# One program block for attention and feed-forward: where x is normalised and where the first feed-forward operands are prepared

## The chip, the cores and the metric

One Trainium2 chip, one core. The metric is the device time of one execution in microseconds (us). The engines are TensorE (PE, and PEld for its weight loads), VectorE (DVE), ScalarE (ACT), GpSimd (POOL) and the queue that issues DMAs (SP).

## The reference

One transformer layer over x of shape 2 x 1024 x 512, in float32:

```python
x = x + layernorm(attention(layernorm(x)))
x = x + layernorm(ffn(layernorm(x)))
```

The attention has 32 query heads on 8 key heads of width 128. Half of its output is a gated linear attention (softmaxed q and k, a state that decays by a gate made from k), half a sliding-window softmax attention in blocks of 64 positions with rope. The sum is rounded to bfloat16 and goes through `Wo`. The feed-forward part is `silu(x W1) * (x W2)`, then `W3`, with 1376 hidden units. Its three weights first go through a simulated NF4 quantisation: for each block of 64 numbers, divide by the largest magnitude, take the nearest of 16 levels, multiply back.

## The kernel before

**Precision.** Every large product is made from float16 pairs: an operand is held as a high and a low half (`xh`, `xl`, `wh`, `wl`), and three matmuls per chunk (high by high, high by low, low by high) stand for one. Making a pair takes a copy to float16 on ScalarE (the high part) and a subtraction on VectorE or GpSimd (the low part).

**Attention.** The rows form 16 tiles of 128. There are 128 turns: for each of the 8 key heads, 16 tiles. A turn `t` is `Tile(i, p)` with `i` from 0 to 31 and `p` from 0 to 3 (an iteration is four turns). It projects keys, values and queries of tile `t`, and at the same time carries on turns `t-1` (`l1`), `t-2` (`l2`) and `t-3` (`l3`), each at a later stage. Each engine has its own list of steps per turn, in a fixed order written out by hand; semaphores join them. Iteration 0 is written out, iterations 1 to 31 are a hardware loop (`Fori`), and three more turns drain the pipeline. TensorE's order:

```python
project_kv(t); decays_and_krT(l1); project_out(l3); gla_scores(l2); turn_q(l1)
inter_and_update(l2); probabilities(l2); scores(l1); project_q(t); qsT_and_ktT(l1); output(l2)
```

(`turn`, from line 949.) `project_out` adds a head's share of the `Wo` product to `rows` through VectorE's `add_out` (line 652). VectorE's order in a turn is `use_k`, `q_sums`, the end of the last quantised piece if `p` is 1 (`nf4_end`, line 691), `gla_k` (which makes `kt`, line 586), `merge`, `add_out`, `state`, `p_max`, `log_decay`, `low_decay`, quantising (`nf4_blocks` or `nf4`, lines 657 to 682), `p_sums`, `use_q` (maximum and rope of the queries), `gla_q` (which makes `qtT`, line 594).

**Weights inside the turns.** Each iteration also loads the next head's slice of the four attention weights (a "job") and splits it: ScalarE's `split_high` (lines 472 and 477), GpSimd's `split_low` (line 330). The last head's iterations load head 0 again. Each iteration quantises one piece of the feed-forward weights (128 x 512): ScalarE takes the absolute value (line 463), VectorE makes 15 steps (line 682), GpSimd adds them (line 342), and the piece goes to a scratch tensor `dequantised` in device memory.

**Before the turns.** VectorE first quantises the 128 columns that are left over (`nf4_rest`, lines 746 to 759). Then all 16 tiles of x get their statistics (line 767), are normalised on ScalarE (line 521), turned by TensorE through four banks (line 815) and split (lines 527 and 787), four tiles at a time; between the groups the four first weight jobs are split, the parts of `Wo` on GpSimd. TensorE waits for all 16 tiles before its first projection (line 879). GpSimd clears `rows` during turn 0 (line 360), which holds the output sum from then on.

**After the turns.** A second program block, with buffers of its own, does the feed-forward part. Weights come back from `dequantised` in blocks of 128 rows ("items"), are turned by TensorE (line 1136), and split (lines 1193 and 1261); x gets the residual addition and two normalisations (lines 1208, 1270, 1288, 1356) and is turned in the same way. Three weight items and four tiles come ahead of everything. Then there are four groups of 512 rows; a group has 11 hidden chunks of 128, and for each chunk 12 matmuls for the gate, 12 for the up part (line 1152), `silu` on ScalarE (line 1220), a product on VectorE (line 1302), a split, and 12 matmuls for the way down (`down`, line 1171). Group 0 has the remaining items between its matmuls; groups 1 to 3 are a loop.

Of the kernel before, what the change touches and what calls it, by code (L numbers as in the profile page):

```python
# [34 lines left out]
MASKED = -1e30  # L56
BLK = 64
NF4_COLS = 3 * FFN * HID // P
NF4_PIECE = 512
NF4_REST = NF4_COLS - STEPS * NF4_PIECE  # L60
# [27 lines left out]

def wait_tile(eng, sem, t, back=0):

    v = t.count() - back
    if isinstance(v, int) and v <= 0:
        return
    eng.wait_ge(sem, v)


def turns(eng, last_lag, turn):

    for p in range(STEP):
        turn(Tile(0, p))  # L100
    with eng.Fori(1, STEPS) as i:
        for p in range(STEP):
            turn(Tile(i, p))
    for p in range(last_lag):
        turn(Tile(STEPS, p))


def layer(nc, x, wq, wk, wv, wo, wf, cosc, sinc, winmask, causal, cumsum, identc, keepc, dq, out):
# [6 lines left out]
    wf_v = wf.rearrange("(p n) -> p n", p=P)  # L115
    dq_v = dq.rearrange("(p n) -> p n", p=P)
    wf_p = wf_v[:, 0:STEPS * NF4_PIECE].rearrange("p (i n) -> p i n", n=NF4_PIECE)
    dq_p = dq_v[:, 0:STEPS * NF4_PIECE].rearrange("p (i n) -> p i n", n=NF4_PIECE)

    with ExitStack() as whole:  # L120
        def sbw(name, shape, dt):
            return whole.enter_context(nc.sbuf_tensor(name, shape, dt))

        def sem(name):
            return whole.enter_context(nc.semaphore(name))

        xh = sbw("xh", [P, NC, TILES, P], F16)
        xl = sbw("xl", [P, NC, TILES, P], F16)
        rows = sbw("rows", [P, TILES, HID], F32)
        ident = sbw("ident", [P, P], F32)  # L130
        bank = [whole.enter_context(nc.psum_tensor(f"bank{j}", [P, 512], F32)) for j in range(8)]
        st = sbw("st", [P, TILES, 6], F32)
        mv = sbw("mv", [P, TILES, 2], F32)
        sd = sbw("sd", [P, TILES], F32)
        rs = sbw("rs", [P, TILES], F32)

        attention(nc, sem, bank, rows, xh, xl, ident, (st, mv, sd, rs), x_rows, wq_v, wk_v, wv_v, wo_v, wf_v, wf_p,
                  dq_v, dq_p, cosc, sinc, winmask, causal, cumsum, identc, keepc)
        ffn(nc, sem, bank, rows, xh, xl, ident, (st, mv, sd, rs), x_rows, out_rows, dq)


def attention(nc, sem, bank, rows, xh, xl, ident, stats, x_rows, wq_v, wk_v, wv_v, wo_v, wf_v, wf_p, dq_v, dq_p,
              cosc, sinc, winmask, causal, cumsum, identc, keepc):

    with ExitStack() as ctx:
        def sb(name, shape, dt=F32):
            return ctx.enter_context(nc.sbuf_tensor(name, shape, dt))


        xn = sb("xn", [P, STEP, HID])  # L150
        xshift = sb("xshift", [P, TILES])

        cos = sb("cos", [P, 2, STEP, P // 2])
        sin = sb("sin", [P, 2, STEP, 2, P // 2])
        win = sb("win", [P, 2, 512], BF16)
        identb = sb("identb", [P, P], BF16)
        cau = sb("cau", [P, 512], BF16)
        cum = sb("cum", [P, 130])
        cumh = sb("cumh", [P, 130], F16)
        keep = sb("keep", [P, 2])  # L160

        raw_qkv = sb("raw_qkv", [P, QW + KVW])
        raw_o = sb("raw_o", [P, HID])
        wh = sb("wh", [P, 8, WW], F16)
        wl = sb("wl", [P, 8, WW], F16)

        qc = sb("qc", [P, 2, 512])
        qs = sb("qs", [P, 2, 512])
# [6 lines left out]
        kc = sb("kc", [P, 2, P])  # L175
        ks = sb("ks", [P, 2, P])
        kabs = sb("kabs", [P, 2, P])
        gh = sb("gh", [P, 2, P], F16)
        gl = sb("gl", [P, 2, P], F16)
        ke = sb("ke", [P, 2, P])  # L180
# [4 lines left out]
        va = sb("va", [P, 4, P])  # L185
        vm = sb("vm", [P, 4, P])
# [13 lines left out]

        f_raw = sb("f_raw", [P, NF4_PIECE])
        f_abs = sb("f_abs", [P, NF4_PIECE])
        f_nrm = sb("f_nrm", [P, NF4_PIECE])
# [32 lines left out]
        acc = rows  # L236

        t_index = lambda t: t.i % (TILES // STEP)
        block = ctx.enter_context(nc.Block())

        @block.sync
        def _(sp):
# [1194 lines left out]
```

## Time and profile before

| what | value |
|---|---|
| median of 3 runs | 1970.0 us (1969.61 to 1970.91) |
| the profiled execution | 1971.56 us |
| its span, first to last instruction | 1969.8 us |
| mean granted TensorE clock | 0.985 |
| busy: TensorE / VectorE / ScalarE / GpSimd | 95% / 73% / 64% / 64% of the span |

The times of the runs are those of whole executions. The span is what the trace covers; the 1.8 us around it are in the time and not in the rows. Busy shares are averages over stages with different limits. A row of the timeline has start, duration, engine, line, operation, and in brackets how long the engine had been idle before it and what released it. A matmul's duration contains its way through the pipeline, so what matmuls cost is read from start to start.

### The profile page before, as it was taken

The page shows a single profiled execution, that of the slowest core. Times are in us where ns is not written, and L with a number is a line of the kernel's source. Part 1 is how long each engine was busy: PE and PEld are TensorE (multiplying, and loading weights), DVE is VectorE, ACT ScalarE, POOL GpSimd, SP SyncE. Part 2 cuts the span into 40 slices and gives each one's busy share as a digit, 9 for nine tenths or more (in the row PEclk, how much of TensorE's full clock was granted, in tenths as well). Part 3 has the DMA queues.
Part 4 walks back from the last instruction along what each step waited for, and adds up shares of the span by engine and source line. Part 5 has one row for each costly group of instructions (what it writes and reads, how often), then busy time and mean ns, then how long its engine had stood idle before and what let it go on. Part 6 is the DMA issues. An engine that isn't in the chain of part 4 may idle for free. (4 is left out here: it accounts for less than half of the span.)

```text
span 1969.8 us, 43595 instructions
## 1 busy us (share of the span) xinstructions
PE 1880.7 (95%) x11700; PEld 1259.0 (64%) x11700; DVE 1432.2 (73%) x3952; ACT 1252.7 (64%) x4898; POOL 1266.3 (64%) x1189
## 2 busy tenths in 40 slices
PE   2899999999999999999999999999999779999997
PEld 2577777677777777776777767777677545444443
DVE  7788888888888888888888888888888664302022
ACT  6577777777777777777777777777777555312121
POOL 4777777777777777777777777777777631212121
PEclk8999999999999999999999999999999989999999
DMA  5000000000000000100000000000000132000000
GB/s 181 28 31 24 24 24 24 29 29 24 24 24 24 24 24 24 32 24 24 24 24 29 24 24 24 24 29 29 24 24 24 68 116 80 23 0 22 0 21 21
DMA packets 47052, 63.87 MB, mean 32 GB/s; under 512 B 5232, under 2 KB 20080, under 8 KB 47024
## 3 DMA queue, kind: packets, MB, share of 16 engines
q1 hardware_dynamic: 47024, 63.52, 10.0%
q8 instruction: 14, 0.23, 0.0%
q14 instruction: 14, 0.11, 0.0%
HBM read 50.86 MB, written 12.65 MB: 32 GB/s over the span
## 5 line engine op out<-in xcount | busy, mean ns | idle before, releaser
L342 POOL TENSOR_TENSOR f_acc<-f_acc,f_s 128x512 f32<-128x512 f32 x416 | 530.8, 1276 | 26.1 <-POOL f_acc L342 0.5
L879 PE MATMUL bank<-wh,xh 128*128 (+1 forms) x1024 | 334.8, 327 | 6.0 <-POOL wl L330 4.2
L879 PE MATMUL bank<-wl,xh 128*128 (+1 forms) x1024 | 334.7, 327 | 0.0
L879 PE MATMUL bank<-wh,xl 128*128 (+1 forms) x1024 | 334.7, 327 | 0.0
L324 POOL TENSOR_TENSOR pr<-pr,rp 128x512 f32<-128x512 f32 x128 | 133.1, 1040 | 210.1 <-DVE rp L616 210.1
L1364 POOL TENSOR_TENSOR hl<-hf,hh 128x512 f16<-128x512 f32 (+1 forms) x44 | 50.8, 1154 | 288.3 <-ACT hh L1233 288.3
L682 DVE TENSOR_SCALAR f_s<-f_nrm 128x512 f32<-128x512 f32 x480 | 227.6, 533 | 4.4
L413 ACT ACTIVATE qe<-bank,nqm 128x128 f32<-128x128 f32 x512 | 180.8, 365 | 78.4 <-DVE qs L547 58.1
L441 ACT ACTIVATE pr<-bank,pmx 128x128 f32<-128x128 f32 x512 | 180.6, 366 | 39.0 <-DVE pmx L609 32.7
L868 PE MATMUL bank<-wh,oT 128*128 (+1 forms) x512 | 194.1, 379 | 2.5 <-ACT oT L482 2.5
L868 PE MATMUL bank<-wl,oT 128*128 (+1 forms) x512 | 194.0, 379 | 0.0
L432 ACT ACTIVATE qrT<-bank 128x512 f32<-128x512 f32 x128 | 76.4, 597 | 177.5 <-PE bank L839 177.5
L1302 DVE SCALAR_TENSOR_TENSOR hf<-bank,sg 128x512 f32<-128x512 f32 (+1 forms) x44 | 30.4, 690 | 218.2 <-PE bank L1152 206.6
L306 POOL TENSOR_TENSOR qc<-qc,qs 128x512 f32<-128x512 f32 x128 | 162.6, 1270 | 15.5 <-DVE qs L547 15.5
L879 PEld LDWEIGHTS bank<-wh,xl 128*128 (+1 forms) x1024 | 100.5, 98 | 66.8 <-issue 0.7
L879 PEld LDWEIGHTS bank<-wl,xh 128*128 (+1 forms) x1024 | 100.5, 98 | 66.5 <-issue 0.6
L609 DVE TENSOR_REDUCE pmx<-bank 128x4 f32<-128x512 f32 x128 | 88.1, 689 | 72.0 <-PE bank L907 72.0
L879 PEld LDWEIGHTS bank<-wh,xh 128*128 (+1 forms) x1024 | 100.8, 98 | 60.3 <-issue 7.4
L907 PEld LDWEIGHTS bank<-krT,qrT 128*128 128x128 f32 x1024 | 135.3, 193 | 4.8
L1152 PE MATMUL bank<-xh,w12h 128*128 (+3 forms) x352 | 135.0, 383 | 2.6 <-DVE xl L1259 1.4
L907 PE MATMUL bank<-krT,qrT 128*128 128x128 f32 x1024 | 135.8, 276 | 0.0
L855 PE MATMUL bank<-ktT,qtT 128*128 128x64 f32 (+1 forms) x1024 | 135.3, 275 | 0.0
(181 smaller groups left out, 5150.1 us busy)
## 6 DMA issues: line engine op xcount, KB each, us to landing
raw_qkv<-wq SPq DMA_DIRECT2D x36, 256.0 KB, 2.4
raw_o<-wo SPq DMA_DIRECT2D x36, 256.0 KB, 2.6
f_raw<-wf SPq DMA_DIRECT2D x33, 256.0 KB, 2.7
dequantised<-f_dq SPq DMA_DIRECT2D x32, 256.0 KB, 2.0
wt<-dequantised SPq DMA_DIRECT2D x31, 256.0 KB, 2.9
rows<-x SPq DMA_DIRECT2D x4, 1024.0 KB, 8.6
xr<-x SPq DMA_DIRECT2D x16, 256.0 KB, 4.4
out<-yo SPq DMA_DIRECT2D x16, 256.0 KB, 2.0
```

The source lines that it names most:

```text
L306: nc.gpsimd.tensor_tensor(qc[:, r, :], qc[:, r, :], qs[:, r, :], ALU.add).then_inc(s["qrope_p"], 1)
L324: nc.gpsimd.tensor_tensor(v, v, rp[:, r, :].unsqueeze(2).to_broadcast([P, GRP, P]), ALU.mult).then_inc(s["pn_p"], 1)
L342: nc.gpsimd.tensor_tensor(f_acc[:], f_acc[:], f_s[:, k % 8, :], ALU.add).then_inc(s["f_ad"], 1)
L413: last = nc.scalar.activation(qe[:, r, h * P:(h + 1) * P], PQ[:, h * P:(h + 1) * P], ACT.Exp, bias=nqm[:, r, h:h + 1], scale=1.0 / WSCALE, ...
L441: last = nc.scalar.activation(pr[:, r, j * P:(j + 1) * P], SC[:, j * P:(j + 1) * P], ACT.Exp, bias=pmx[:, r, j:j + 1], accum_out=psm[:, r, ...
L609: nc.vector.tensor_reduce(pmx[:, r, :], SC[:].rearrange("p (h n) -> p h n", h=GRP), AX.X, ALU.max, negate=True).then_inc(s["pmx_d"], 1)
L682: nc.vector.tensor_scalar(f_s[:, k % 8, :], f_nrm[:], float(BOUND[k]), float(DELTA[k]), ALU.is_gt, ALU.mult).then_inc(s["f_sd"], 1)
L855: last = nc.tensor.matmul(X1[:, j * P:j * P + keys], qtT[:, r, b, 2 * hp:2 * hp + 2, :].rearrange("p h n -> p (h n)"), ktT[:, r, 0:keys], ...
L868: last = nc.tensor.matmul(PW[:], oT[:, t.p % 2, h].rearrange("p b n -> p (b n)"), w[:, sl + h, QW + KVW:WW], start=(h == 0 and k == 0), st ...
L879: last = nc.tensor.matmul(dst, av, w[:, sl + c, lo:hi], start=(n == 0), stop=(n == 3 * NC - 1))
L907: last = nc.tensor.matmul(SC[:, j * P:(j + 1) * P], qrT[:, r, b, 2 * hp:2 * hp + 2, :].rearrange("p h n -> p (h n)"), keys, start=False, s ...
L1152: last = nc.tensor.matmul(dst[0:n, :], ww[:, d, off + c * P:off + c * P + n], x4, start=(k == 0), stop=(k == 3 * NC - 1))
```

## The change

- Both blocks become one program block with one hand-placed SBUF arena. Feed-forward buffers lie on attention buffers that are no longer used by then.
- Only the first four tiles of x are normalised and turned ahead of the turns. Tile `n + 2` is turned in turn `n` for turns 2 to 13, through the bank `PW` that `project_out` also uses; its normalisation is in the turn before. Statistics of tiles 4 to 7 come ahead of turn 0, those of the two later groups at the end of turns 2 and 6.
- The inverse deviation there is `exp(-0.5 ln(v))`, on the table that the turns use anyway. In the feed-forward part the first four tiles use this form too, the others keep root and reciprocal.
- The first four weight jobs are loaded to separate places and split in one step of 768 columns each; the `Wo` parts are split in turn 0, on ScalarE (high) and GpSimd (low).
- `rows` is not cleared (but for three tiles at turn 15): the first thirteen `add_out` copy in place of adding.
- The 128 left-over columns are spread over pieces 29 and 30, which are 576 wide. The absolute value moves into VectorE's maximum.
- Iterations 0 to 3 and 28 to 31 are written out, 4 to 27 are the loop. In the last four there are no weight reloads.
- In turns 115 to 124 the residual and both normalisations of the first four tiles are done, and eight early items are turned and split: gate and up weights of chunks 0 and 1, and tiles 0 to 3.
- The drain of the last turns is interleaved by hand with chunks 0 and 1 of group 0.

The core of the diff (many lines left out):

```diff
+PEEL = 4
+LATE = 28
...
 def turns(eng, turn):
+    for i in range(PEEL):
+        for p in range(STEP):
             turn(Tile(i, p))
+    with eng.Fori(PEEL, LATE) as i:
...
+    for i in range(LATE, STEPS):
...
 # queue of DMAs
+                if i == LATE:
+                    wait_tile(sp, s["wo_done"], Tile(LATE, 0).back(1))
+                    sp.wait_ge(s["f_out"], 16 * i)
+                    for t in range(STEP):
+                        load_residual(t)
+                    for n in range(4):
+                        load_ffn(n)
             store_piece(STEPS - 1)
+            wait_tile(sp, s["wo_done"], last_turn)
+            for t in range(STEP, 2 * STEP):
+                load_residual(t)
             sp.wait_ge(s["f_out"], 16 * STEPS)
+            for n in range(4, len(jobs)):
+                load_ffn(n)
...
 # ScalarE, in a turn
+                if n in (0, 3, 7):
+                    x_deviation({0: 1, 3: 2, 7: 3}[n])
+                if n is not None and 0 <= n - LAST - 4 < STEP:
+                    tile_deviation("att", n - LAST - 4)
+                if n is not None and 0 <= n - LAST - 7 < STEP:
+                    tile_deviation("new", n - LAST - 7)
+                k_exps(t)
+                if n == 0:
+                    for job in range(NC):
+                        split_high(0, job, 3)
...
 # ScalarE, after the turns
+            copy_o(l2)
+            copy_pa(l1)
+            silu(0, 0)
+            high_hidden(0, 0)
+            copy_o(l1)
+            silu(0, 1)
+            for item in alone:
+                high(item)
+            high_hidden(0, 1)
+            later_deviation("att")
+            for t in range(STEP, 2 * STEP):
+                normalise("att", t)
+            for c in range(2, FC):
+                for item in within[c][0:3]:
+                    high(item)
...
 # VectorE, in a turn
+                if x_tile_at(n):
+                    x_low(x_tile_at(n), PW)
+                if item_at(n):
+                    low(item_at(n))
+                if n is not None and 0 <= n - LAST - 3 < STEP:
+                    statistics("att", range(n - LAST - 3, n - LAST - 2))
+                if n is not None and 0 <= n - LAST - 4 < STEP:
+                    tile_shift("att", n - LAST - 4)
+                if n is not None and 0 <= n - LAST - 6 < STEP:
+                    statistics("new", range(n - LAST - 6, n - LAST - 5))
+                if n is not None and 0 <= n - LAST - 7 < STEP:
+                    tile_shift("new", n - LAST - 7)
                 if l1.real():
                     p_sums(l1)
...
+                if n in (2, 6):
+                    x_statistics({2: 2, 6: 3}[n])
+                if n in (0, 4, 8):
+                    x_shift({0: 1, 4: 2, 8: 3}[n])
...
 # VectorE, ahead of and after the turns
+            x_statistics(0)
+            first_low(0)
+            x_shift(0)
+            first_low(1)
+            for t in range(STEP):
+                x_low(t, x_bank[t])
+            first_low(2)
+            first_low(3)
...
+            add_out(l1)
+            statistics("att", later(1))
+            for item in alone:
+                low(item)
+            hidden(0, 1)
+            statistics("att", later(2))
+            statistics("att", later(3))
+            later_shift("att")
+            for c in range(2, FC):
+                for item in within[c]:
+                    low(item)
...
 # TensorE, in a turn and after the turns
+                if x_tile_at(n):
+                    if l3.real():
+                        wait_tile(pe, s["acc_d"], l3)
+                    turn_x(x_tile_at(n), PW)
+                if item_at(n):
+                    wait_tile(pe, s["acc_d"], l3)
+                    turn_item(item_at(n))
+                project_q(t)
...
+            probabilities(l2)
+            pe.wait_ge(r["low"], len(early))
+            wait_tile(pe, s["q_exp"], l1)
+            half_hidden(0, 0, "g", [])
+            scores(l1)
+            qsT_and_ktT(l1)
+            output(l2)
...
+            half_hidden(0, 0, "u", [])
+            project_out(l2)
+            gla_scores(l1)
+            inter_and_update(l1)
+            probabilities(l1)
+            half_hidden(0, 1, "g", [])
+            output(l1)
+            half_hidden(0, 1, "u", [])
+            project_out(l1)
+            for item in alone:
+                turn_item(item)
+            wait_tile(pe, s["acc_d"], l1)
+            down(0, 0)
+            for c in range(2, FC):
+                todo = list(within[c])
+                pe.wait_ge(r["low"], where[("u", c)] + 1)
+                half_hidden(0, c, "g", todo)
+                half_hidden(0, c, "u", todo)
+                down(0, c - 1)
```

`LAST` is 112, `n` the number of the turn, `alone` the items W3 chunk 0 and gate and up chunk 2 (items 8 to 10; items 11 to 13 belong to chunk 2 and are turned one after every three matmuls). An item may be turned only when the low part of the item two before it is done, as the two banks alternate. A gate chunk waits for `silu` of the chunk before, as there is one bank for it.

## Rows read from the trace of the kernel before

**Rows 1.** Windows by stage: length; busy time of PE, PEld, DVE, ACT, POOL; clock, DMA, GB/s.
```profile
0.00:48.50 48.50, 14.03 (x64) 12.79 (x65) 35.86 (x101) 31.20 (x62) 19.17 (x27) 0.82 0.55 184
48.50:1546.10 1497.60, 1478.17 (x9768) 1054.08 (x9769) 1266.21 (x3591) 1088.59 (x4612) 1154.49 (x1086) 1.00 0.08 25
1546.10:1700.60 154.50, 130.83 (x683) 74.68 (x682) 77.13 (x167) 78.14 (x140) 42.80 (x36) 0.92 0.27 84
1700.60:1969.80 269.20, 257.67 (x1189) 117.40 (x1187) 53.02 (x95) 54.76 (x84) 49.81 (x41) 0.99 0.04 16
```
**Rows 2.** Windows over one iteration: turns with p 0 and 1, then 2 and 3.
```profile
1407.00:1430.40 23.40, 23.10 (x153) 16.20 (x150) 21.57 (x62) 17.11 (x74) 16.76 (x18) 1.00 0.10 34
1430.40:1453.90 23.50, 23.50 (x163) 17.11 (x161) 18.27 (x53) 17.13 (x72) 19.46 (x18) 1.00 0.05 17
```
**Rows 3.** Timeline of TensorE in the first turns.
```profile
48.53 0.37 PE L879 MATMUL bank<-wh,xh 128*128 128x256 f16 x1 [4.22 <-POOL wl L330]
...
63.52 0.58 PE L899 MATMUL bank<-win,identb 128*128 128x512 bf16 x1 [0.78 <-ACT qrT L432]
...
86.44 0.66 PE L839 MATMUL bank<-ident,qc 128*128 128x128 f32 x4 [1.05 <-POOL qc L306]
```
**Rows 4.** Windows of 2 us at the start; GB/s is the last column.
```profile
2.00:4.00 2.00, 0.00 (x0) 0.00 (x0) 1.13 (x5) 0.02 (x1) 0.00 (x0) 1.00 0.86 188
...
14.00:16.00 2.00, 0.00 (x0) 0.00 (x0) 1.84 (x8) 0.09 (x1) 0.00 (x0) 1.00 1.04 388
```
**Rows 5.** VectorE: small instruction early and in the turns (min/median/max ns), statistics of four tiles.
```profile
3.38 0.16 DVE L749 SCALAR_TENSOR_TENSOR f_safe<-f_max 128x2 f32<-128x2 f32 x1
...
L661 DVE SCALAR_TENSOR_TENSOR f_safe<-f_max x32: 560/950/1270, 56.1 to 1508.9; 128x8 f32 x31, 128x8 f32<-128x8 f32 x1
...
1605.91 2.46 DVE L1270 BATCH_NORM_STATS2 new_st<-rows 128x6 f32<-128x512 f32 x4
...
1608.68 0.45 DVE L1277 TENSOR_SCALAR new_sd<-new_mv 128x4 f32<-128x4 f32 x1
```
**Rows 6.** Groups by line: count, busy us, mean ns, idle before.
```profile
L682 DVE TENSOR_SCALAR f_s<-f_nrm 128x512 f32<-128x512 f32 x480 | 227.6, 533 | 4.4
...
L472 ACT ACTIVATE raw_o<-raw_o 128x512 f32<-128x512 f32 x32 | 20.4, 638 | 0.0
...
L787 DVE TENSOR_TENSOR xl<-bank,xh 128x512 f16<-128x512 f32 x16 | 9.9, 679 | 5.8 <-ACT xh L527 5.7
```
**Rows 7.** Timeline of TensorE late in the loop; turn 124 begins at 1499.10.
```profile
1492.04 0.60 PE L839 MATMUL bank<-ident,qc 128*128 128x128 f32 x4
1492.48 1.02 PE L923 MATMUL bank<-qtT,sr 128*128 128x512 f32 x2
...
1498.67 0.59 PE L944 MATMUL bank<-pa,va 128*128 128x256 f32 x2
1499.10 0.27 PE L879 MATMUL bank<-wh,xh 128*128 x1
```
**Rows 8.** Timeline of TensorE between the last turn and group 0.
```profile
1568.69 0.66 PE L1136 MATMUL bank<-ident,wt 128*128 128x128 f32 x4 [3.58 <-DMA wt<-dequantised]
1570.45 1.97 PE L1136 MATMUL bank<-ident,wt 128*128 128x128 f32 x8 [1.10 <-DMA wt<-dequantised]
1579.54 3.68 PE L1136 MATMUL bank<-ident,xn 128*128 128x128 f32 x16 [7.12 <-ACT xn L1208]
...
1591.91 1.08 PE L1136 MATMUL bank<-ident,wt 128*128 128x128 f32 x4 [4.27 <-DVE w3l L1261]
```
**Rows 9.** Timeline of SP's queue and of ScalarE at the same place.
```profile
1566.13 1.30 SPq L1091 DMA_DIRECT2D wt<-dequantised  x3
1567.47 2.10 SPq L1083 DMA_DIRECT2D xr<-x  x4
...
1593.65 1.28 ACT L1220 ACT_TABLE_LOAD   x1
1594.95 0.60 ACT L1220 ACTIVATE sg<-bank 128x512 f32<-128x512 f32 x1
```

More of the change, by code:

```diff
@@ L241, in _, with rows_of, after @@
+        def rows_of(g, q):
+            return rows[:].rearrange("p (g q) n -> p g q n", q=STEP)[:, g, q, :]
+        def after(eng, sm, per, g, n):
+            v = g * per + n
+            if isinstance(v, int) and v <= 0:
+                return
+            eng.wait_ge(sm, v)
+        last_turn = Tile(STEPS - 1, STEP - 1)
+        block = whole.enter_context(nc.Block())
         @block.sync
@@ L299, in _ @@
+            group(0)
+            with sp.Fori(1, TILES // STEP) as g:
+                group(g)
+            for q in range(STEP):
+                sp.wait_ge(f_out[q], 16 * (TILES // STEP))
         @block.gpsimd
@@ L534, in _ @@
+            finish(0)
+            with act.Fori(1, TILES // STEP) as g:
+                for c in range(FC):
+                    silu(g, c)
+                    high_hidden(g, c)
+                finish(g)
         @block.vector
@@ new lines, in _ @@
+            hidden(0, 1)
[5 more added lines that the diff above has]
+                    low(item)
+                hidden(0, c)
+                if c <= TILES // STEP:
+                    statistics("new", later(c - 1))
+                if c == TURN_FROM:
+                    later_shift("new")
+            finish(0)
+            with dve.Fori(1, TILES // STEP) as g:
+                for c in range(FC):
+                    hidden(g, c)
+                finish(g)
@@ L946, in output, with turn_item @@
                 last.then_inc(s["o_done"], 1)
+            def turn_item(item):
+                n = where[item]
+                if item[0] == "x":
+                    pe.wait_ge(r["xn"], item[1] + 1)
+                else:
+                    k = jobs.index(item)
+                    pe.wait_ge(w_in[k % 4], 16 * (k // 4 + 1))
+                if n >= len(early) + 2:
+                    pe.wait_ge(r["low"], n - 1)
+                src, dst, _, _ = shown(item)
+                for c in range(NC):
+                    rows_in = src[c].shape[0]
+                    last = nc.tensor.transpose(dst[:, c, :], src[c], ident[0:rows_in, 0:rows_in])
+                last.then_inc(r["turned"], 1)
             def turn(t):
-                l1, l2, l3 = t.back(1), t.back(2), t.back(3)
-                if t.real():
-                    project_kv(t)
+                l1, l2, l3, n = t.back(1), t.back(2), t.back(3), number(t)
+                project_kv(t)
                 if l1.real():
```

1164 lines of the change are left out of this document (552 added, 612 removed).

## The prediction

> **What bounds the kernel now.** The page comes first, for the busy shares; they name no stage. The table of windows by stage splits the span into four [rows 1]. TensorE works 1880.7 of the 1969.8 us in them together, 95%, so only its idle time and its slow clock can be won back, and the rows say where they lie. Before the first projection, 48.5 us pass and TensorE works 14.0 of them. In the 1497.6 us of turns it works 1478.2. From the end of turn 127 to the second feed-forward group (called the join below) it works 130.8 of 154.5 at a mean clock of 0.92. The last 269.2 us hold three groups, which the change leaves alone; their 1189 matmuls in 257.7 us also give the price of one, 0.217 us. So the prize is some 34 us at the start and 24 us at the join, with what the clock loses. What could spoil it is the next engine: VectorE is busy for 21.6 of 23.4 us in the first two turns of an iteration, and for 18.3 of 23.5 in the last two [rows 2]. The change moves VectorE work into just such turns.
>
> **The start.** Before, TensorE's first projection starts at 48.53 us, behind all sixteen tiles and four weight jobs [rows 3]. After, it needs four tiles, four jobs and the constants. Transfers first: x's first quarter and the identity are 1.11 MB; at 188 GB/s in the first busy window and 388 in the last of the six after it [rows 4] they are in at 5.9 us, the four jobs (1.57 MB) at about 10, the constants (1.6 MB) at about 14.5, the second quarter at about 17. VectorE's statistics of four tiles take 3.2 us [rows 5] (9.1), `first_low(0)` with 768 columns 1.0 from 0.68 for 512 [rows 6] (10.1), the shift 0.2 (10.3). ScalarE needs 0.64 us for 512 columns [rows 6], so some 2.9 for four tiles (13.2), 1.8 for two `first_high` (15.0), 2.3 for the high parts (17.3). VectorE follows with the last low part (18.0), two `first_low` (20.0) and four casts (22.2). The first projection thus starts near 22.3: 26.2 us gained (24 if the transfers run a fifth slower, 28 if the casts overlap).
>
> The fill of the pipeline grows. From first projection to first scores it is 15.0 us now [rows 3]. Four splits of Wo, formerly on GpSimd, stand on ScalarE in turn 0 ahead of everything of turn 1: two passes of 0.64 each [rows 6], 5.1 us. Nothing is known of how much falls where ScalarE waited anyway (0 to 5.1); I take 1.9, because GpSimd's clearing of the rows, which held up the queries' rotation, goes. One later wait on GpSimd (1.05 us at 86.44) [rows 3] goes too: 1.0 gained.
>
> Twelve tiles are now turned inside turns 2 to 13. TensorE pays four transposes each, 0.44 us from start to start [rows 7]: 5.3 us. ScalarE's high part and normalisation (0.64 each) hide in its idle quarter (it works 17.1 of 23.4) [rows 2]; if not, 12 times 1.3. VectorE pays 0.68 per low part, 3.2 for each of two later statistics, and the shifts. A shift reads two SBUF operands. Such an instruction took 0.16 us before GpSimd started and 0.95 in the middle of the turns, 1.27 at most [rows 5]; I take 0.95, as GpSimd works there too. Statistics run at their usual speed beside GpSimd (2.46 for four) [rows 5].
>
> The Trainium skill, "SBUF — State Buffer", section "Who interferes with whom", says that a VectorE instruction with two SBUF inputs and a GpSimd instruction reading SBUF exclude each other for a whole instruction. That speaks against moving shifts into the turns: at a full wait of 1.27 us the eleven shifts cost 14.0 us of VectorE, by the median 10.4, by the quiet row 1.8. The trace agrees in direction.
>
> Of VectorE's extra work I count what exceeds its idle time. The two blocks of statistics come at the end of turns 2 and 6, ahead of next turn's keys: about 1.5 each after the slack of a loose pair. Shifts and low parts in tight pairs (1.8 idle, half of it latency) leave about 1.5. Sum 4.5 (0 to 9). The start: -26.2 + 1.9 - 1.0 + 5.3 + 4.5 = -15.5 us.
>
> **The turns between.** The absolute value leaves ScalarE (one pass over 512 columns per iteration, 0.64 [rows 6]), where there was room: nothing. Seven fewer loop iterations: at a loop's edge, before turn 124, the next matmul starts 0.43 us after the last pair, as anywhere [rows 7]: nothing. If straight-line code needed fetching it would show as gaps in the turns that are already written out; the waits shown there follow GpSimd and the copies of ScalarE [rows 3].
>
> **Turns 115 to 124.** TensorE turns eight early items, 3.5 us, moved from the join. VectorE gets eight low parts (5.5), eight statistics of 0.81 (6.5), eight shifts of 0.95 (7.6), and an eighth more quantising for two wide pieces (227.6 / 32 / 8 = 0.9 each) [rows 6]: 21.4 us. Pair by pair: turns 116 and 117 get 4.2 and have 1.3 of cover (0.4 TensorE, 0.9 idle): 2.9 left. Turns 118 and 119 get 6.6 and have about 4.9: 1.7. Turns 120 and 121 get 4.9 against 1.8: 3.1. The pieces leave 0.9. Sum 8.6; bounds 0 (all hidden) and 17.9 (none but TensorE's 3.5). ScalarE loses two passes of the useless weight reload per turn (0.4 to 0.64 each) and gets a high part, a normalisation and two small steps; with its idle quarter that is hidden, and without cover it would cost about 1 us in each of ten turns. GpSimd loses the low part of that reload and gets four residual additions: level. On SP's queue four residual and four weight loads go out once turn 111 is projected, into the place of four reloads per turn that are gone; they are wanted from turn 117 on, five turns later. Together +12.1 us.
>
> **The join.** TensorE's busy time falls by the eight items that it turned there on a slow clock or cold: 0.66 + 1.97 + 3.68 for seven [rows 8] and 0.44: 6.7, so 124.1. Its idle time is new. (1) Gate chunk 1 needs `silu(0, 0)`, which ScalarE has behind `copy_pa` of turn 127: copy 0.64, table load 1.28, silu 0.60 [rows 6, 9], 2.6 us. (2) The weights of `alone` are issued only after `wo_done` of the last turn, behind four residual loads: issues 2.10 + 0.43, landing 2.1 (from issue end to first transpose) [rows 8, 9], or 1 MB ahead of them at 388 GB/s; 6 us (4.6 to 7). (3) After `alone`, VectorE does `hidden(0, 1)` 0.7, statistics of two groups 6.4, the shift with ScalarE's root 1.0; ScalarE normalises four tiles 2.9, then splits item 11: 0.64, VectorE 0.68: 12.3 us. TensorE meanwhile has `down(0, 0)` 2.6 and 2.8 of chunk 2, and then item 13 waits for item 11: 6.9 us. (4) Small waits, 3 (0 to 6). Sum 18.5, so the join takes 142.6 against 154.5: -11.9. Slow clock: after the wait of 4.27 the transposes took 1.08 instead of 0.60 [rows 7, 8]; two long waits before and two after, so I count it equal.
>
> **Sum.** -15.5 + 12.1 - 11.9 = -15.3. The profiled execution took 1971.56 us and the median 1970.0, 1.6 less: 1971.6 - 15.3 - 1.6 = 1954.7, say 1955.
>
> **Rivals.** *VectorE's work is absorbed.* For it: the loose pairs hold 5.2 us of idle time. Against: the tight ones hold 1.8. Without the 4.5 and 8.6: 1955 - 13 = 1942. *The join has no long waits* (loads and statistics finish under TensorE's work): without (2) and (3), 1955 - 13 = 1942; against it stands the order of SP's and VectorE's queues. *The join is no better*, new waits costing the old 24: 1955 + 12 = 1967, hardly a change. *Slower:* VectorE becomes the bound of the peeled turns. Place: turns 0 to 13 and 115 to 124. Price: early 8.2 + 6.4 + 2.9 and late 21.4 = 38.9, all on the path, TensorE's 8.8 under it: -26.2 + 0.9 + 38.9 - 11.9 = +1.7, or 1972; with shifts at 1.27, 1975. It decides from where nine tenths of VectorE's extra work shows as TensorE's wait; the idle 5.2 per loose pair speaks against.
>
> **Chances.** Forecast 0.45 (own range 1947 to 1963); absorbed 0.22; smooth join 0.12; join no better 0.12; VectorE the bound 0.09. Fast cases reach to 1937 together, slow ones to 1968 with a tenth above. A change within 0.2% (3.9 us) is what a measurement of this kernel can't tell from none: faster takes the first three and a third of the fourth, 0.83; same the rest of it, 0.09; slower 0.08.
>
> **What would show it.** First projection matmul near 22 us, first scores some 17 us later. Turns 2 to 13 longer by 0.4 to 1 us, with waits for `kt` or `qtT` after turns 2 and 6. Turns 116 to 121 longest, VectorE without idle time there. TensorE idle 2 to 3 us before gate chunk 1, 5 to 7 before the first `alone` transpose (released by a DMA), about 7 inside chunk 2 (released by VectorE's low part). A first projection after 30 us, gaps in peeled turns that no semaphore explains, or a join above 150 us would make the prediction wrong.

## The result, and the profile after

The changed kernel takes 1960.44 us (median of 5 runs, 1958.39 to 1960.95) against 1970.01 for the kernel before (5 runs, 1969.61 to 1970.91). The ratio is 0.9951, 95% interval 0.9938 to 0.9964: faster by 9.6 us (0.5%, clear of the noise), where 15 were forecast. The profiled execution took 1959.31 us with a span of 1957.5, which is 12.3 less than the span before; 1.1 of the gap between 12.3 and 9.6 is that this execution lies below its own median, 1.6 that the one before lay above.

First the windows by stage, cut at the same events as [rows 1] (first projection, end of turn 127, second feed-forward group).
```profile
0.00:21.00 21.00, 3.50 (x17) 3.32 (x18) 11.06 (x25) 9.59 (x15) 0.73 (x5) 0.93 0.93 331
21.00:1543.70 1522.70, 1489.33 (x9847) 1062.36 (x9848) 1304.16 (x3671) 1096.17 (x4618) 1148.35 (x1073) 1.00 0.08 26
1543.70:1688.20 144.50, 125.87 (x650) 69.67 (x649) 65.20 (x138) 68.85 (x123) 37.00 (x32) 0.94 0.26 76
1688.20:1957.50 269.30, 257.63 (x1189) 117.46 (x1187) 52.99 (x95) 54.76 (x84) 49.82 (x41) 0.99 0.04 16
```
Beside [rows 1]: the start is 27.5 us shorter, the join 10.0, the last groups are the same, and the turns are 25.1 us longer: two thirds of what the ends win is given back there. To see in which turns, the time from each turn's first decay matmul to the next turn's was taken in both traces and subtracted (after less before, us):

| stretch | difference |
|---|---|
| to the decays of turn 1 | -27.6 |
| turns 1 to 17 | +10.3 (turn 1 +1.39, 3 +1.51, 7 +1.71, 8 +2.01, 16 +1.46) |
| turns 18 to 112 | 0.0, most turns 11.50 in both |
| turns 113 to 125 | +15.0 (116 +1.07, 117 +0.83, 118 +0.44, 119 +3.60, 120 +3.62, 121 +1.67, 122 +0.53, 123 +1.21, 124 +2.34, 125 -0.42) |
| turns 126, 127 and join | -10.0 |

TensorE at the start, timeline rows that answer to [rows 3]:
```profile
20.98 0.37 PE L1250 MATMUL bank<-wh,xh 128*128 128x256 f16 x1 [6.16 <-DVE cumh L1099]
...
35.66 1.11 PE L1205 MATMUL bank<-ident,qc 128*128 128x128 f32 x4 [5.78 <-POOL qc L451]
37.56 0.58 PE L1270 MATMUL bank<-win,identb 128*128 128x512 bf16 x1 [0.78 <-ACT qrT L594]
```
The last thing that the first projection waits for is a cast of VectorE's, as the prediction worked out. From there to the first scores it is 16.6 us.

TensorE's waits in turns 113 to 125, by what ended them (total us, times, longest); the first row is the kernel before, which has no other wait there.
```profile
PE bank L926 <- DVE kt L586: 1.1, 4, 0.3
...
PE bank L1214 <- DVE qtT L872: 6.4, 5, 2.6
PE bank L1297 <- DVE kt L862: 2.5, 3, 1.5
PE bank L1239 <- DVE w L1028: 1.0, 1, 1.0
PE bank L1239 <- DVE xl L1026: 1.0, 1, 1.0
```
All of them end with VectorE. What it does meanwhile stands in its groups over turns 116 to 125 (busy us, mean ns); the first row is the quantising (`f_s`) of the same turns before.
```profile
L682 DVE TENSOR_SCALAR f_s<-f_nrm 128x512 f32<-128x512 f32 x36 | 16.1, 506 | 0.4
...
L963 DVE TENSOR_SCALAR f_s<-f_nrm 128x576 f32<-128x576 f32 (+1 forms) x36 | 24.5, 740 | 0.1
...
L982 DVE BATCH_NORM_STATS2 new_st<-rows 128x6 f32<-128x512 f32 x4 | 2.7, 683 | 0.0
L1026 DVE TENSOR_TENSOR xl<-bank,xh 128x512 f16<-128x512 f32 x4 | 2.7, 670 | 0.0
L982 DVE BATCH_NORM_STATS2 att_st<-rows 128x6 f32<-128x512 f32 x4 | 2.7, 669 | 0.0
L1028 DVE SCALAR_TENSOR_TENSOR w<-bank,w 128x512 f16<-128x512 f32 x4 | 2.7, 667 | 0.0
...
L994 DVE SCALAR_TENSOR_TENSOR att_shift<-att_mv,att_rs 128x1 f32<-128x1 f32 x4 | 0.6, 149 | 0.0
L994 DVE SCALAR_TENSOR_TENSOR new_shift<-new_mv,new_rs 128x1 f32<-128x1 f32 x4 | 0.6, 148 | 0.0
```
Two lines differ from what was counted on. The shifts are cheap, 0.15 us and not 0.95. The 36 quantising steps (`f_s`) take 24.5 us; over the same turns before they took 16.1. The wider pieces explain some 1 us of it: a step that overlaps no instruction of GpSimd's has a median of 0.45 us after and 0.42 before, and 30 steps are wide. The rest is in the steps that do overlap one of GpSimd's additions. In the trace after there are ten, of 1092 to 1673 ns, beside 26 of 416 to 460; before there were six, of 518 to 1499, beside 30 of 411 to 427. The timelines of VectorE, then of GpSimd, in turns 118 and 119 show such a meeting:
```profile
1423.06 4.03 DVE L963 TENSOR_SCALAR f_s<-f_nrm 128x576 f32<-128x576 f32 x5
...
1429.70 0.18 DVE L894 RECIPROCAL rp<-psm 128x4 f32<-128x4 f32 x1
...
1438.39 4.77 DVE L963 TENSOR_SCALAR f_s<-f_nrm 128x576 f32<-128x576 f32 x4
```
```profile
1421.13 4.54 POOL L488 TENSOR_TENSOR f_acc<-f_acc,f_s 128x576 f32<-128x576 f32 x3
1429.95 1.04 POOL L469 TENSOR_TENSOR pr<-pr,rp 128x512 f32<-128x512 f32 x1 [4.29 <-DVE rp L894]
...
1434.81 7.67 POOL L488 TENSOR_TENSOR f_acc<-f_acc,f_s 128x576 f32<-128x576 f32 x5
```
GpSimd waits 4.29 us for `rp` (the reciprocal of the probabilities' sums), which VectorE makes only after the items that the change added to the turn (low part, statistics, shifts). GpSimd's next additions last until 1442.48. Three of VectorE's next four steps run beside them and take 1.24, 1.67 and 1.66 us; the fourth begins at 1442.72 and takes 0.45. During the added items themselves GpSimd stands still.

The join, TensorE's timeline, which answers to [rows 8]:
```profile
1564.97 0.39 PE L1379 MATMUL bank<-xh,w 128*128 128x512 f16 x1 [2.60 <-ACT sg L748]
...
1579.66 1.97 PE L1331 MATMUL bank<-ident,wt 128*128 128x128 f32 x8 [6.75 <-DMA wt<-dequantised]
1582.28 1.09 PE L1331 MATMUL bank<-ident,wt 128*128 128x128 f32 x4 [0.65 <-DVE w L1028]
...
1596.07 1.09 PE L1331 MATMUL bank<-ident,wt 128*128 128x128 f32 x4 [4.91 <-DVE w L1028]
```
And windows in it (PEclk is the third column from the end):
```profile
1562.40:1572.80 10.40, 7.83 (x36) 3.81 (x36) 1.38 (x2) 4.19 (x6) 2.02 (x2) 1.00 0.07 25
1572.80:1579.70 6.90, 0.15 (x2) 0.04 (x1) 3.52 (x10) 0.00 (x0) 0.00 (x0) 0.86 0.78 256
1579.70:1590.80 11.10, 10.45 (x41) 5.93 (x41) 8.11 (x21) 3.70 (x5) 1.15 (x1) 0.62 0.70 204
1590.80:1602.50 11.70, 6.79 (x21) 2.95 (x20) 2.59 (x7) 6.58 (x10) 4.94 (x4) 0.71 0.51 151
1602.50:1688.20 85.70, 83.27 (x453) 46.35 (x452) 40.99 (x76) 48.16 (x76) 20.25 (x17) 1.00 0.20 57
```
The three waits that were forecast are all there. The clock is full through the 2.60 us wait; it is lower after the wait of 6.75 (0.62) and around that of 4.91 (0.71).

### The profile page after: what moved, and what is told of

The parts are those of the page before. It is cut to its first block, busy times and chain, and to the rows that moved or that the text cites. A ratio compares the mean times of both kernels' runs of the same rounds, so it can differ in the third digit from the quotient of the medians.

```text
span 1957.5 us, 42161 instructions
## 1 busy us (share of the span) xinstructions
PE 1876.3 (96%) x11698; PEld 1252.8 (64%) x11698; DVE 1433.4 (73%) x3926; ACT 1229.4 (63%) x4840; POOL 1235.9 (63%) x1150
## 4 chain that ended last, share of the span: by engine, by line
PE 62%; DVE 16%; issue 14%; POOL 3%; ACT 2%; DVEq 1%; DMA 0%; SPq 0%; POOLq 0%; ACTq 0%
PE bank L1250 18%; PE bank L1239 8%; PE bank L1278 6%; PE bank L1221 4%; PE bank L1294 4%; PE bank L1315 4%; PE bank L1379 3%; PE bank L1287 3%; DVE f_s L963 2%; PE bank L1205 2%; PE bank L1304 2%; POOL hl L527 2%; DVE f_nrm L953 2%; PE bank L1270 1%; PE bank L1297 1%
## 5 line engine op out<-in xcount | busy, mean ns | idle before, releaser
L488 POOL TENSOR_TENSOR f_acc<-f_acc,f_s 128x512 f32<-128x512 f32 (+1 forms) x416 | 534.3, 1284 | 30.6 <-POOL f_acc L488 0.4
L1250 PE MATMUL bank<-wh,xh 128*128 (+2 forms) x1024 | 334.9, 327 | 7.3 <-DVE cumh L1099 6.2
L1250 PE MATMUL bank<-wl,xh 128*128 (+2 forms) x1024 | 335.0, 327 | 0.0
L1250 PE MATMUL bank<-wh,xl 128*128 (+2 forms) x1024 | 334.7, 327 | 0.0
L963 DVE TENSOR_SCALAR f_s<-f_nrm 128x512 f32<-128x512 f32 (+1 forms) x480 | 240.9, 561 | 3.7
L1379 PE MATMUL bank<-xh,w 128*128 (+3 forms) x704 | 224.8, 382 | 3.8 <-ACT sg L748 3.8
L456 POOL TENSOR_TENSOR kc<-kc,ks 128x128 f32<-128x128 f32 x128 | 72.2, 564 | 117.0 <-DVE ks L823 117.0
```

What stands on the lines that cost most here:

```text
L488: nc.gpsimd.tensor_tensor(f_acc[:, 0:w], f_acc[:, 0:w], f_s[:, k % 8, 0:w], ALU.add)\
L963: nc.vector.tensor_scalar(f_s[:, k % 8, 0:w], f_nrm[:, 0:w], float(BOUND[k]), float(DELTA[k]), ALU.is_gt, ALU.mult).then_inc(s["f_sd"], 1)
L1250: last = nc.tensor.matmul(dst, av, w[:, sl + c, lo:hi], start=(n == 0), stop=(n == 3 * NC - 1))
L1379: last = nc.tensor.matmul(dst[0:n, :], w12[c][:, ww, "gu".index(kind), d, 0:n], x4, start=(k == 0), stop=(k == 3 * NC - 1))
```

## The experiments

Three questions: are the join's waits the order of queues; is the late turns' excess VectorE's added work or its meeting with GpSimd; and what the clearing of the rows costs. Each kernel is the changed one with the edit shown, shortened. "Late turns" are turns 113 to 125 (+15.0 over before; the expectations say 14.9). "Join" is here counted from the decays of turn 127 to the end, the last three groups included (413.9 us).

Two things limit the comparisons. Each ratio is to the kernel before in the same session, and its median moved between 1969.18 and 1970.74 us from session to session; so a difference of about 1 us between two kernels' times shows nothing by itself, and the readings go by stretches of the traces. And TensorE's clock is not the same in all traces: here is turn 119 in the changed kernel, then in e1, whose edit lies behind the turns (PEclk is the third column from the end).
```profile
1427.27:1442.37 15.10, 12.39 (x84) 8.71 (x81) 13.45 (x34) 9.33 (x40) 11.84 (x10) 1.00 0.01 2
...
1427.08:1443.75 16.67, 13.94 (x84) 9.79 (x81) 13.71 (x36) 9.57 (x40) 11.92 (x10) 0.90 0.01 1
```
Both hold the same wait of 2.64 us for `qtT`. Behind it the clock stays full in the changed kernel, e2 and e10, and the late turns are +15.0 in all three. It falls in e1, e7 (0.90 on the mean of the turn) and e11 (0.81), whose late turns are not edited either: turn 119 is 1.6 to 3.0 us longer, turn 120 1.2 to 2.3 shorter, and the late turns are +15.4, +15.3 and +15.6. The traces of e4 and e13 have such a fall in turn 119 too, those of e5 and e9 in turn 120.

**e1, the loads of `alone` early.**
```
             store_piece(STEPS - 1)
+            sp.wait_ge(s["f_out"], 16 * STEPS)
+            for n in range(4, 8): load_ffn(n)
             wait_tile(sp, s["wo_done"], last_turn)
             for t in range(STEP, 2 * STEP): load_residual(t)
-            sp.wait_ge(s["f_out"], 16 * STEPS)
-            for n in range(4, len(jobs)):
+            for n in range(8, len(jobs)):
```


> SP issues the loads of the three items of alone, and of the one after them, as soon as the last dequantised piece is stored, ahead of its wait for the projection of turn 127 and of four residual loads; nothing else changes. Theory (the two long waits of the join are set by the order of queues): the wait of 6.75 us before the first transpose of alone, which a DMA ended, disappears; the third item of alone then waits some 3 us for VectorE's low part, which stands behind statistics of 2.46 + 0.36 us; the rest of the join moves forward unchanged, with the wait of 4.91 us before the next item still there. Join 413.9 - 5.2 = about 408.7 us from the first matmul of turn 127's decays to the end, time about 1955. Rival (the statistics chain on VectorE sets the end of this stretch anyway): the 5 us come back as a longer wait at item 13, join 413 or more, time 1959 to 1960.

Measured: 1954.85 us, ratio 0.9916 (0.9900 to 0.9933); join 409.4, 4.5 less. TensorE's timeline:
```profile
1574.63 1.04 PE L1333 MATMUL bank<-ident,wt 128*128 128x128 f32 x8
1579.12 0.63 PE L1333 MATMUL bank<-ident,wt 128*128 128x128 f32 x4 [3.46 <-DVE w L1030]
...
1592.45 1.09 PE L1333 MATMUL bank<-ident,wt 128*128 128x128 f32 x4 [5.60 <-DVE w L1030]
```
The load wait is gone, 3.46 of it comes up behind the statistics, and the chain's wait grows from 4.91 to 5.60. The theory holds. The eight transposes take 1.04 us instead of 1.97, now that no long wait precedes them.

**e2, the first silu early.**
```
-            copy_pa(l1)
             silu(0, 0)
+            copy_pa(l1)
             high_hidden(0, 0)
```


> ScalarE does the first silu, with its table load, ahead of the copy of the probabilities of turn 127 instead of behind it. Theory: TensorE's wait of 2.60 us before gate chunk 1 goes, and as the loads of alone are issued only after the last projection, everything behind it moves by the same amount: join 413.9 - 2.6 = 411.3 us, time about 1957.8. Rival: the load wait of 6.75 us grows by what is saved (it would if the store of the last piece set it): join 413.9, time 1960.4.

Measured: 1956.76 us, ratio 0.9928 (0.9911 to 0.9944); join 410.7, 3.2 less. The wait for `sg` no longer appears, that for the loads is 6.3 us, all others are as they were. The theory holds.

**e3, small statistics.**
```
-    nc.vector.bn_stats(st[:, t, :], rows[:, t, :])
+    m = BLK if (kind == "x" and t >= 2 * STEP) or (kind != "x" and t < STEP) else HID
+    nc.vector.bn_stats(st[:, t, :], rows[:, t, 0:m])
```


> The bn_stats of x's tiles 8 to 15 (in turns 2 and 6) and of the first four tiles' two norms (turns 115 to 121) read 64 of 512 columns; the rest of these tiles is left out of their statistics. That takes about 0.45 of 0.61 us from each, 1.8 from turn 2 and from turn 6, 3.6 in all from turns 115 to 121. Theory (VectorE's added work is what lengthens these turns, and most of it is on the path): turn 3 loses 1.2 of its 1.51 us, turn 7 1.2 of 1.71, turns 113 to 125 3 of their 14.9; time 1960.4 - 5.4 = 1955. Rival (the late turns are lengthened by GpSimd, whose additions VectorE's quantising steps wait for): turns 113 to 125 lose under 1 us.

Measured: 1953.07 us, ratio 0.9907 (0.9891 to 0.9924). Turn 3 lost 1.86 us, turn 7 1.27, turn 8 0.45; the late turns are +11.7, 3.3 less; TensorE's waits for `qtT` there fall from 6.4 to 3.9. VectorE's work is on the path in both places, nearly in full. But it is a fifth of the late excess, so the larger part was still open.

**e4, small residual.**
```
+    m = BLK if t < STEP else HID
-    nc.gpsimd.tensor_tensor(rows[:, t, :], rows[:, t, :], xr[...][:], ALU.add)
+    nc.gpsimd.tensor_tensor(rows[:, t, 0:m], rows[:, t, 0:m], xr[...][:, 0:m], ALU.add)
```


> GpSimd's residual addition of the first four tiles covers 64 of 512 columns (448 columns of these tiles keep the sum without the residual); it shrinks from 1.27 us to about 0.3, some 1 us in each of turns 117 to 120. Theory (VectorE's added work): GpSimd's time matters only through the quantising steps that it slows, so turns 113 to 125 lose 1 to 2 of their 14.9 us; time 1958.5 to 1959.5. Rival (GpSimd's late additions are the cause): they lose 4 us or more, and the quantising steps of turns 118 and 119 (4.03 us for five and 4.77 for four) come back to 2 to 3 us; time under 1956.5. If nothing changes, GpSimd's residuals are not on the path at all.

Measured: 1959.13 us, ratio 0.9943 (0.9927 to 0.9960); late turns +14.5, steps 23.2 us. That is 0.5 less than in the changed kernel, and 0.8 to 0.9 less than in e1 and e7, whose clock falls in turn 119 as it does here. The rival falls: the residual additions are nearly off the path. The theory's 1 to 2 us were a little too many as well.

**e5, the wide pieces later.** `NF4_WIDE = (30, 31)` instead of `(29, 30)`.

> The two pieces of 576 columns are 30 and 31 instead of 29 and 30, so turns 116 to 119 quantise 512 columns, and turns 124 to 127 the 576. Theory (the late turns are lengthened by VectorE's added items and by the quantising steps that run beside GpSimd's additions, whatever their width): an eighth less in turns 116 to 119 takes 0.9 us of VectorE and about 2 us of GpSimd from them, and the same comes up again in turns 124 to 127; turns 113 to 125 lose 1 to 2 us, the stretch to the end of turn 127 within 1 us of before, time 1959 to 1961. Rival (the wide pieces make the contention, since GpSimd's chain of additions only just fits a turn): turns 118 and 119 go back from 15.1 us to under 13, and the time falls by 4 or more.

Measured: 1960.43 us, ratio 0.9957 (0.9941 to 0.9974); late turns +14.5. Turn 119 lost 0.95 us; turn 120 gained 0.89, at a clock of 0.89 instead of 1.00. Narrower steps in turns 116 to 119 leave the late turns nearly as long, so the width is not the main cause.

**e9, the sums' reciprocal first.** In VectorE's turn:
```
                     nf4(t)
+                if l1.real():
+                    p_sums(l1)
                 if x_tile_at(n):
...
                     tile_shift("new", n - LAST - 7)
-                if l1.real():
-                    p_sums(l1)
                 use_q(t)
```


> VectorE forms the reciprocal of the probabilities' sums ahead of the low part, statistics and shifts that were added to a turn, instead of behind them; the work is the same. Theory (part of the late turns' excess is VectorE's quantising slowed beside GpSimd, because GpSimd waits for that reciprocal and runs late): in turns 117 to 121 GpSimd's scaling of the probabilities, its residual and its next additions start 1.5 to 2.7 us earlier; the 36 quantising steps of turns 116 to 124, 24.5 us, fall to about 21, and turns 113 to 125 from 14.9 us over before to 11 to 12; time 1957. Rival (the sum of VectorE's work sets these turns, in whatever order): 14 to 15 us as before, time 1960.

Measured: 1966.13 us, ratio 0.9983 (0.9973 to 0.9992); late turns +19.8. Both expectations fall: it is 5.7 us slower than the changed kernel. The steps are as slow as in the changed kernel (24.6 us); GpSimd now waits 2.96 us for VectorE's rotation products instead. The shifts became dear:
```profile
L994 DVE SCALAR_TENSOR_TENSOR att_shift<-att_mv,att_rs 128x1 f32<-128x1 f32 x4 | 3.4, 844 | 0.0
L994 DVE SCALAR_TENSOR_TENSOR new_shift<-new_mv,new_rs 128x1 f32<-128x1 f32 x4 | 1.9, 486 | 0.0
```
They take 5.3 us for eight instead of 1.2. GpSimd now scales probabilities and adds residuals while VectorE makes the shifts. So the prediction's price of a shift, 0.95 us, is near what it costs beside a working GpSimd; in the changed kernel GpSimd happens to wait there. That these 4.1 us are most of the 4.8 by which the late turns grew is not shown: TensorE's waits for `qtT` grew by 1.8 us and those for `kt` by some 1, and in e14 below dear shifts go with shorter late turns.

**e12, small additions.**
```
-    w = width_of(t.i)
     for k in NF4_STEPS[t.p]:
+        w = BLK if isinstance(t.i, int) and t.i in (29, 30) and k > 1 else width_of(t.i)
         pool.wait_ge(s["f_sd"], t.i * 15 + (k + 1))
```


> GpSimd adds up pieces 29 and 30 (in turns 117 to 124) over 64 of 576 columns after the first addition of each; the other columns of these two pieces stay without the later steps. Its 13 later additions of 1.41 us each become some 0.3. Theory (the quantising steps of the late turns, 24.5 us for 36 against 16.1 in the kernel before, are slow because they meet GpSimd's additions there, and that lies on the path): the 36 steps fall to 17 us, and turns 113 to 125 from 14.9 us over before to about 9; time 1954. Rival (the time of the steps is only how they fill a stretch that something else sets): the steps get faster, but the turns stay at 13 or more over.

Measured: 1952.21 us, ratio 0.9909 (0.9893 to 0.9926); late turns +6.6, 8.4 less; the 36 steps 13.9 us. Each step by its minimum, median and maximum in ns, first in the changed kernel, then here:
```profile
L963 DVE TENSOR_SCALAR f_s<-f_nrm x36: 416/452/1673, 1404.6 to 1519.2; 128x576 f32<-128x576 f32 x30, 128x512 f32<-128x512 f32 x6
```
```profile
L963 DVE TENSOR_SCALAR f_s<-f_nrm x36: 419/453/460, 1404.6 to 1510.8; 128x576 f32<-128x576 f32 x30, 128x512 f32<-128x512 f32 x6
```
The median is the same; what goes is the tail to 1673 ns, and no step overlaps an addition any more. VectorE's busy time over turns 116 to 125 falls by 10.6 us, as much as the steps'. GpSimd also has 28 us less to do (62.2 busy us instead of 90.5), but that alone is no rival: in neither trace does any engine's wait in these turns (of over 0.15 us) end with GpSimd. So the meeting of steps and additions is on the path. The 8.4 us are an upper bound of what the change added by it, as e12 also takes away the six meetings that the kernel before had: its steps took 16.1 us, these 13.9.

**e13, the added items last.** In VectorE's turn the low part, statistics and shifts stand behind `p_sums`, `use_q` and `gla_q`.

> VectorE does the items added to the late turns (low part, statistics, shifts) behind its work on the turn's queries instead of ahead of it, with the reciprocal of the probabilities' sums ahead of both. Theory A (VectorE's order matters through GpSimd: the shifts took 0.15 us where GpSimd waited for VectorE, and 0.84 and 0.49 where the reciprocal was formed first): GpSimd now has its scaling, residual and rotation to do while VectorE makes statistics and shifts, the eight shifts take some 5 us instead of 1.2, and turns 113 to 125 come to 18 or more over before; time 1964 or more. Theory B (GpSimd's additions start earlier, since the rotation no longer waits behind the added items, and meet fewer quantising steps): the 36 steps fall from 24.5 to 20 us or less, and the turns to 12 or less; time 1957.

Measured: 1962.48 us, ratio 0.9964 (0.9950 to 0.9978); late turns +16.2, steps 21.2 us, shifts 1.9. Neither theory's time came: the shifts stayed cheap, against A, and the steps got faster, as B has it, but the turns did not, for a third reason: TensorE's waits for `qtT` are gone, but its output projection, which shares a bank with the items, waits for their low parts:
```profile
L1239 PE MATMUL bank<-wh,oT 128*128 128x512 f16 x40 | 15.6, 391 | 9.8 <-DVE w L1028 5.0 <-DVE xl L1026 4.8
```

**e10, no clearing.** `PEEL = 5`; `add_out` copies for all sixteen tiles; GpSimd's memset and VectorE's wait for it go.

> Five iterations instead of four are written out ahead of the loop, so the first output of all sixteen tiles is copied over the rows, and GpSimd's clearing of three tiles in turn 15 goes (1.38 us). Theory: turn 16, 1.46 us longer than before with a wait for the rotated queries on GpSimd, goes back to 11.5; nothing else moves, time 1959. Rival (written-out turns cost something): turns 16 to 19 get longer and the gain is lost.

Measured: 1959.87 us, ratio 0.9955 (0.9939 to 0.9972). Turn 16 is +0.18 instead of +1.46, turns 17 to 112 agree with the kernel before to 0.1 us in all, written out or not. The theory holds in the trace; the time alone would not show it.

**e7, three orders of the join.** e1 and e2, and:
```
 # VectorE
             add_out(l1)
-            statistics("att", later(1))
             for item in alone: low(item)
             hidden(0, 1)
+            statistics("att", later(1))
+            for item in within[2]: low(item)
             statistics("att", later(2))
 # ScalarE
             high_hidden(0, 1)
-            later_deviation("att"), normalise 4 to 7
             ... high(item) for the three items of chunk 2, silu(0, 2)
+            later_deviation("att"), normalise 4 to 7
```


> Three changes of order in the join: the loads of alone early and the first silu early, as in the two runs of one edit each, and the statistics chain put back: VectorE makes the low parts of alone ahead of the statistics of group 1, and those of chunk 2 ahead of the statistics of groups 2 and 3; ScalarE splits the three items of chunk 2 and does its silu ahead of the root and the four normalisations. Theory (each long wait of the join is the order of one queue): the join was 413.9, with the first two edits 4.5 and 3.2 less in their own runs; the third takes the 4.91 us before item 13 and some 2 more of the wait behind alone: 413.9 - 7.7 - 5.5 = about 400.7, time 1960.4 - 13 = 1947. Rival (the chain of statistics, root, normalisation, residual and second statistics is as long as TensorE's work, so it ends late wherever it stands): the waits come up again in chunks 3 to 5, and the join stays at 405 or more, time 1952.

Measured: 1949.25 us, ratio 0.9902 (0.9885 to 0.9918); join 403.7. Between the two: the third order gives 2.5 us, not 5.5. The wait behind `alone` falls to 1.07, but the chain's wait comes up again in chunk 3, and longer:
```profile
1572.16 0.63 PE L1336 MATMUL bank<-ident,wt 128*128 128x128 f32 x4 [1.07 <-DVE w L1031]
...
1596.08 1.08 PE L1336 MATMUL bank<-ident,wt 128*128 128x128 f32 x4 [8.18 <-DVE w L1031]
```
VectorE's low parts of chunk 3 stand behind its second statistics, which wait for GpSimd's residuals and ScalarE's normalisations. This chain has to be shortened or spread, not moved.

**e11, the three orders and no clearing.**

> The three changes of order in the join (loads of alone early, first silu early, statistics behind the low parts) with the five written-out iterations that do without GpSimd's clearing of the rows. In their own runs the join took 403.6 us with the first three, and turn 16 was 1.3 us shorter with the last, nothing else moving. Theory (the two stretches don't touch): 1949.3 - 1.0 = about 1948. Rival (the fifth iteration's gain is eaten by later waits): 1949.3 or more.

Measured: 1947.76 us, ratio 0.9886 (0.9869 to 0.9902). As expected.

**e14, e11 with the late statistics and shifts behind the queries.** The order is that of e13, but the low part stays ahead.

> The kernel of e11, and in the late turns VectorE makes the statistics and shifts behind its work on the turn's queries, while the low part stays ahead of it. In the run with all of the added items behind the queries, TensorE's output projection waited 9.8 us in ten turns for the low part, but the 36 quantising steps fell from 24.5 to 21.2 us and the waits for the decayed queries went. Theory: with the low part early the 9.8 us go and most of the rest stays, turns 113 to 125 come to 8 to 11 us over the kernel before instead of 14.9 to 15.6; time 1943. Rival (what is put behind the queries only delays the next turn's keys, on an engine without idle time there): 14 to 16 us as before, time 1947 to 1949.

Measured: 1945.83 us (1945.54 to 1946.16), ratio 0.9879 (0.9863 to 0.9896), the lowest time of all, 14.6 us under the changed kernel. Its interval overlaps that of e11. The late turns are +14.3, the rival's size: the waits for `qtT` fall from 5.3 to 2.2 us against e11, those for `kt` rise from 2.1 to 3.8 and for low parts from 1.1 to 2.6; the steps take 25.3 us and the shifts 3.8, beside a GpSimd that works. The late turns are 1.3 us shorter than in e11, but only 0.7 shorter than the +15.0 of the kernels whose clock stays full there, as it does here. So about half of the 1.3 is e11's slow clock in turn 119; no run shows whether e14's shorter waits in turn 119 (0.87 us at most instead of 2.64) are why its clock stayed up.

## Why the sign was right and the gain smaller than forecast

**The start, -15.5 forecast, -17.3 measured.** First projection at 20.98 instead of 22.3. The fill grew by 1.6 (1.9 forecast), though not where said: the queries' rotation still waits for GpSimd, 5.78 us, now behind four low parts of Wo. The wait of 1.05 that was to go, in turn 3, went; but GpSimd's clearing, which the prediction took for gone, stands in turn 15 (three tiles) and costs 1.46 in turn 16; e10 shows it. That step failed. The transposes cost 0.43 to 0.44 where nothing else happens (turns 10 and 11), as counted. VectorE's part was 4.5; turns 2 to 15 are 7.7 longer, less 5.3 for transposes and with the 1.05 added back that is 3.4, mostly in turns 3 and 7, as said, and 8, and e3 takes 3.6 away there.

**The turns between, 0 forecast, 0.0 measured**, looped or written out.

**The late turns, +12.1 forecast, +15.0 measured.** The step that failed is the pricing of VectorE's extra work. Its sum was nearly right, 21.4 forecast against 19.9 measured (121.4 busy us less the 101.5 of the same turns before), by two opposite errors, which is luck. Shifts were put at 7.6 us and took 1.2. The quantising steps were to cost 1.8 more, an eighth for the wide pieces, and cost 8.4 more, as ten of them meet an addition of GpSimd's where six did before. The prediction priced the contention on the new instructions and not on those already there. Why they meet more often is argued, not shown: GpSimd is late behind `rp` in the trace after, but e9, which makes `rp` early, left the steps at 24.6 us. The place moved too: turns 119 and 120 grew most, not 116, 117, 120 and 121; and turns 122 to 125, for which the sum by pairs has nothing of VectorE's, took 3.7 us more, 1.3 of them transposes. The Trainium skill, "SBUF — State Buffer", section "Who interferes with whom", says that a VectorE instruction in a two-port performance mode, which `tensor_scalar` can enter, and a GpSimd instruction exclude each other for their whole length. The runs agree: 1092 to 1673 ns for a step beside an addition, at most 460 without. They agree too with the rule on two SBUF inputs in the same section of the Trainium skill, which the prediction weighed: 0.15 us a shift where GpSimd waits, 0.84 and 0.49 on the mean where it works (e9).

**The join, -11.9 forecast, -10.0 measured.** TensorE's idle time is 144.50 - 125.87 = 18.6 us, 18.5 were forecast, by parts 2.60 (2.6), 6.75 (6), 4.91 at item 13 (6.9) and 4.4 of small ones (3); that the sum fits so well is in part luck, as the errors of the parts cancel. The term that was mis-sized is TensorE's busy time, 125.9 us instead of 124.1. The eight items were taken out at the price that they had at a low clock, 6.7 us (3.5 at 0.44 each), and the rest was counted as equal; it fell by 5.0 only. A part of the low clock stayed and fell on other matmuls (0.62 and 0.71 in two windows above): behind the waits of 6.75 and 4.91 the 512-column matmuls start 0.43 us apart until about 1588 and 1602, and 0.22 apart from there on. And e1 shows eight transposes at half their time once the wait ahead of them goes.

**The sum**: 1.8 better at the start, 2.9 worse late, 1.9 worse in the join makes -12.3 instead of -15.3, the profiled executions' difference; the start's better result hides part of the late miss. The forecast's last term, the profiled execution 1.6 above the median, was of the other sign after (1.1 below): 2.7 more.

**The rivals.** "Absorbed" is out: VectorE's work is on the path in both stretches. "No long waits in the join" and "no better" are out. "VectorE the bound" came nearest late, where 19.9 us of extra work made 15.0, of which 3.5 are TensorE's; at the start its idle time held most of it.

## What to carry to other kernels

Ask of work moved into a busy stretch not only what it costs, but what it delays on the neighbouring engine, and which long-standing instructions then meet each other: here the quantising steps, of which the change only made some an eighth wider, took 8.4 us more, seven times the moved shifts. The price of an instruction that contends depends on what the other engine does at that moment, so it changes when the order does. A chain that ends late can come up again at the next consumer when only its place in a queue is changed (here 4.91 us became 8.18).

## What the runs showed of the hardware

A quantising step of 576 columns took 0.45 us alone and up to 1.67 beside GpSimd's additions; a shift of one column 0.15 and up to 1.02 (e9) and 1.23 (e14). A statistic of 512 columns took 0.68 us beside GpSimd's work as without it (e9, changed kernel). TensorE's granted clock was 0.62 and 0.71 on the mean in the windows behind its wait of 6.75 us and around that of 4.91, so between its two levels (1.2 and 2.4 GHz), and 1.00, the upper one, through a wait of 2.60. Behind a wait of 2.64 in turn 119 it stayed at 1.00 in three kernels and was 0.81 to 0.90 on the mean of the turn in three others with the same turns.
